# Four row buffers for the expert gathers, two shared halves issued behind the first gathers, and block additions at the end

### What does this kernel compute?

```python
topk_idx, topk_w = _gate(x, gate_w, gate_bias)      # 4 of 32 experts for each token
out = _moe(x, topk_idx, topk_w, w1, w2, w3)
shared = jax.nn.silu(x @ shared_gate) * (x @ shared_up) @ shared_down
...
buf = jnp.zeros((E, CAP, H), x.dtype).at[flat_e, slot].set(x_rep, mode='drop')   # 128 rows an expert
h = jax.nn.silu(jnp.einsum('ech,ehf->ecf', buf, w1)) * jnp.einsum('ech,ehf->ecf', buf, w3)
ob = jnp.einsum('ecf,efh->ech', h, w2)
y = ob[flat_e, jnp.minimum(slot, CAP - 1)]
...
return (y.reshape(n, K, H) * topk_w[:, :, None]).sum(1)
```

### Which lines change?

There are four row buffers in place of two, and a gather goes out as soon as the rows of the expert four before it have been read. GpSimd makes six halves of the shared product before the first gathers (five before), then issues four gathers (two before), then makes the last two halves. ScalarE's order of the last halves is fitted to that. At the end, the rank buffers are added in blocks of four tiles, placed between the PSUM additions of the shared product, and the result is stored in four transfers of 4, 2, 1 and 1 tiles (eight of one tile before). Some semaphores are merged so that there are enough for the two further buffers.

```diff
-    BEFORE_ROWS = 5
+    BEFORE_ROWS = 6
+    LOGITS, PLACES, TABLE = 1, 2, 2
+    XE = 4
...
-        xe = sb("xe", [P, 2, DX])
+        xe = sb("xe", [P, XE, DX])
...
-                pool.indirect_dma_start(xe[:, e % 2, :], None, xtab, bass.IndirectOffsetOnAxis(ap=idx[:, e:e + 1], axis=0),
-                                        bounds_check=N, oob_is_err=False).then_inc(xe_loaded[e % 2], 16)
+                pool.indirect_dma_start(xe[:, e % XE, :], None, xtab, bass.IndirectOffsetOnAxis(ap=idx[:, e:e + 1], axis=0),
+                                        bounds_check=N, oob_is_err=False).then_inc(xe_loaded[e % XE], 16)
...
-            gather(0)
-            gather(1)
+            for e in range(XE):
+                gather(e)
             for n in range(BEFORE_ROWS, 2 * CC):
                 shared_half(pool, n, False)
             for e in range(E + 2):
-                if e + 2 < E:
+                if e + XE < E:
                     pool.wait_ge(xe_used, e + 1)
-                    gather(e + 2)
+                    gather(e + XE)
                 if e >= 2:
                     scatter(e - 2)
...
+            shared_high(2 * CC - 3)
             gate(2 * CC - 2)
             gate(2 * CC - 1)
             w13_high(0, 0, 32)
             up(2 * CC - 2)
             up(2 * CC - 1)
-            shared_high(2 * CC - 3)
+            shared_high(2 * CC - 2)
             rows_high(0, 0)
             w13_high(1, 1, 32)
+            shared_high(2 * CC - 1)
             rows_high(1, 1)
-            shared_high(2 * CC - 2)
-            shared_high(2 * CC - 1)
...
-            for t in range(T):
-                sp.wait_ge(combined, (t + 1) * PAR)
-                sp.dma_start(o[t], xres[:, t, :]).then_inc(out_stored, 16)
+            sp.wait_ge(combined, 3)
+            store(0, 4)
+            sp.wait_ge(combined, 4)
+            store(4, 6)
+            sp.wait_ge(s_added, 7)
+            store(6, 7)
+            sp.wait_ge(s_added, 8)
+            store(7, 8)
...
-            for t in range(T):
-                down_added(t)
-                if t >= 3:
-                    combine(t - 3)
-            for t in range(T - 3, T):
-                combine(t)
+            def combine(r, h, added, sums):
+                t = slice(h * T // 2, (h + 1) * T // 2)
...
+                dve.tensor_tensor(xres[:, t, :], xres[:, t, :], yb[:, t, r, :], ALU.add).then_inc(combined, 1)
+
+            down_added(0, 0)
+            down_added(1, 0)
+            combine(0, 0, 2, 0)
+            down_added(2, 1)
+            down_added(3, 1)
+            combine(0, 1, 0, 0)
+            down_added(4, 2)
+            combine(1, 0, 4, 1)
+            down_added(5, 2)
+            combine(1, 1, 6, 2)
+            down_added(6, 4)
+            down_added(7, 4)
...
-                if not (last and q >= RING - 2):
-                    turn_x(q % 2, i * 64 + 16 * (q // 2 + 2))
+                    turn_x(q % 2, (q + 2) % XE, i * 32 + 16 * ((q + 2) // XE + 1))
```

More of the change, by code:

```diff
@@ L1405, in stage_c @@
         w13_hl = [[chunks(g["split"][:, 2 * b + s, :], CC) for s in range(2)] for b in range(2)]
-        gb_loaded = sem("gb_loaded")
         w_lo = c3["w_lo"]
         consts = sem("c_consts")
-        logits = sem("logits")
-        score_ready = sem("score_ready")
+        biased_ready = sem("biased_ready")
+        route_mm = sem("route_mm")
         r_steps = sem("r_steps")
@@ L1415, in stage_c @@
         rows_stored = sem("rows_stored")
-        pos_done = sem("pos_done")
         hot_ready = sem("hot_ready")
-        table = sem("table")
         sg_proj = sem("sg_proj")
@@ L1427, in stage_c @@
         s_added = sem("s_added")
-        xe_loaded = [sem(f"xe_loaded{i}") for i in range(2)]
+        xe_loaded = [sem(f"xe_loaded{i}") for i in range(XE)]
         xe_turned = sem("xe_turned")
@@ L1467, in _ @@
         def _(sp):
-            sp.dma_start(gb[:, :], a["gate_bias"].to_broadcast([P, E])).then_inc(gb_loaded, 16)
+            sp.dma_start(gb[:, :], a["gate_bias"].to_broadcast([P, E])).then_inc(biased_ready, 16)
             def load13(e, q):
@@ L1487, in _ @@
             sp.dma_start(rows[:, :, D:DX], words[:, :, :]).then_inc(rows_stored, 16)
-            sp.wait_ge(table, 2)
+            sp.wait_ge(route_mm, TABLE + 2)
             load13(6, 6)
@@ L1523, in _, with store @@
                     sp.dma_start(yb[:, t, r, :], yr[:, t, r, :]).then_inc(ew_loaded[2 * r + h], 16)
-            o = out.rearrange("(t p) d -> t p d", p=P)
-            for t in range(T):
-                sp.wait_ge(combined, (t + 1) * PAR)
-                sp.dma_start(o[t], xres[:, t, :]).then_inc(out_stored, 16)
-            sp.wait_ge(out_stored, 16 * T)
+            o = out.rearrange("(t p) d -> p t d", p=P)
+            def store(t0, t1):
+                sp.dma_start(o[:, t0:t1, :], xres[:, t0:t1, :]).then_inc(out_stored, 16)
+            sp.wait_ge(combined, 3)
[6 more added lines that the diff above has]
+            store(7, 8)
+            sp.wait_ge(out_stored, 16 * 4)
         @block.gpsimd
@@ L1578, in _ @@
                 norm.high(act, t, t % 2)
-            act.wait_ge(logits, 1)
-            act.activation(score[:, :, :], LG, ACT.Sigmoid).then_inc(score_ready, 1)
+            act.wait_ge(route_mm, LOGITS)
+            act.activation(score[:, :, :], LG, ACT.Sigmoid).then_inc(biased_ready, 1)
             def gate(n):
@@ L1667, in _ @@
             st.done(dve.tensor_reduce(own[:, :], ident.rearrange("p (h e) -> p e h", h=HI), AX.X, ALU.add))
-            dve.wait_ge(gb_loaded, 16)
-            dve.wait_ge(score_ready, 1)
+            dve.wait_ge(biased_ready, 16 + 1)
             then(dve.tensor_tensor(biased[:, :, :], score[:, :, :],
@@ L1712, in _ @@
             rank = count[:, 1, :, E // 2:]
-            dve.wait_ge(pos_done, 1)
+            dve.wait_ge(route_mm, PLACES)
             then(dve.tensor_scalar(high[:, :, :], PS, -(LO - 1) / 2, ROUND, ALU.add, ALU.add))
@@ L1741, in _ @@
             for i in range(2):
-                dve.wait_ge(table, i + 1)
+                dve.wait_ge(route_mm, TABLE + i + 1)
                 then(dve.tensor_tensor(picked, TB[i], own[:, :].unsqueeze(1).to_broadcast([P, LOH, E]), ALU.mult))
@@ L1757, in rows @@
                     dve.wait_ge(y_stored[slot % 4], stored)
-                dve.tensor_copy(we[:, slot:slot + 1], xe[:, b, bass.ds(e + WT, 1)])
-                dve.tensor_scalar(ne[:, slot:slot + 1], xe[:, b, bass.ds(e + TO, 1)], float(NOWHERE), None,
+                dve.tensor_copy(we[:, slot:slot + 1], xe[:, slot % XE, bass.ds(e + WT, 1)])
+                dve.tensor_scalar(ne[:, slot:slot + 1], xe[:, slot % XE, bass.ds(e + TO, 1)], float(NOWHERE), None,
                                   ALU.add).then_inc(xe_used, 1)
@@ L1798, in _, with down_added @@
             turns = E // RING * 32
-            def down_added(t):
+            def down_added(t, sums):
                 dve.wait_ge(sd_proj, t + 1)
+                if sums:
+                    dve.wait_ge(combined, sums)
                 dve.tensor_tensor(xres[:, t, :], xres[:, t, :], pb[down_bank(t)][:, :], ALU.add).then_inc(s_added, 1)
[L1804 to L1811, removed]
-            for t in range(T):
-                down_added(t)
-                if t >= 3:
-                    combine(t - 3)
-            for t in range(T - 3, T):
-                combine(t)
+            def combine(r, h, added, sums):
+                t = slice(h * T // 2, (h + 1) * T // 2)
+                dve.wait_ge(ew_loaded[2 * r + h], turns + 16)
+                if added:
+                    dve.wait_ge(s_added, added)
+                if sums:
+                    dve.wait_ge(combined, sums)
+                dve.tensor_tensor(xres[:, t, :], xres[:, t, :], yb[:, t, r, :], ALU.add).then_inc(combined, 1)
[11 more added lines that the diff above has]
+            down_added(7, 4)
         @block.tensor
@@ L1841, in _ @@
                                     lambda s, c: w["gw"][s][:, c, :], range(CC))
-            ins.then_inc(logits, 1)
+            ins.then_inc(route_mm, 1)
             for n in (1, 2):
@@ L1853, in _ @@
                                     start=(u == 0), stop=(u == t))
-            ins.then_inc(pos_done, 1)
+            ins.then_inc(route_mm, 1)
             gate_up(1, 3)
@@ L1865, in _ @@
                                     start=(t == 0), stop=(t == T - 1))
-                ins.then_inc(table, 1)
+                ins.then_inc(route_mm, 1)
             for m in range(2):
@@ L1876, in down, with turn_x @@
                               lambda s, c: w["sd"][s][:, c, :], range(CC)).then_inc(sd_proj, 1)
-            def turn_x(b, loads):
-                pe.wait_ge(xe_loaded[b], loads)
+            def turn_x(b, x, loads):
+                pe.wait_ge(xe_loaded[x], loads)
                 for c in range(CC):
-                    ins = pe.transpose(pb[b][:, c * P:(c + 1) * P], xe[:, b, c * P:(c + 1) * P], ident)
```

(5 more changed lines are left out.)

### What did one profiled run look like?

One profiled execution on the slowest core, in us unless ns is written; L12 is line 12 of the kernel. 1 busy time (PEld: TensorE's weight loads), 2 busy tenths in 40 slices (PEclk: granted clock), 3 DMA queues, 4 the chain that ended last, 5 costly groups with the idle time before them and its releaser, 6 DMA issues. The chain is left out here.

```text
span 1216.2 us, 21775 instructions
## 1 busy us (share of the span) xinstructions
PE 1112.5 (91%) x8140; PEld 620.7 (51%) x8140; DVE 746.2 (61%) x1343; ACT 567.2 (47%) x823; POOL 434.5 (36%) x357
## 2 busy tenths in 40 slices
PE   6799999999999999899999899999988957788897
PEld 3345555555555555445445445444544455566663
DVE  5745677676776777737536635743777754545555
ACT  6655565555655554226315414512633334545550
POOL 2002333333333345347405703811532434343441
PEclk9999999999999999999999999999999979889999
DMA  7001111111010150079702801520103378779635
GB/s 313 1 18 36 34 34 52 34 52 34 34 52 34 50 157 1 10 229 295 203 1 93 251 4 52 184 77 0 36 1 123 99 260 287 291 260 314 230 57 208
DMA packets 40005, 136.84 MB, mean 113 GB/s; under 512 B 9810, under 2 KB 10066, under 8 KB 32786
## 3 DMA queue, kind: packets, MB, share of 16 engines
q1 hardware_dynamic: 32786, 124.45, 30.7%
q0 software_dynamic: 7168, 11.69, 3.6%
HBM read 125.22 MB, written 17.04 MB: 117 GB/s over the span
## 5 line engine op out<-in xcount | busy, mean ns | idle before, releaser
L89 PE MATMUL psum<-xT_hi,split 128*128 128x512 f16 x768 | 233.8, 381 | 10.8 <-PEq L843 4.8
L409 POOL TENSOR_TENSOR ksb<-fneg,ksb 128x512 f16<-128x512 f32 x64 | 74.1, 1158 | 281.4 <-ACT ksb L465 281.4
L89 PE MATMUL psum<-xT_lo,split 128*128 128x512 f16 x384 | 146.1, 381 | 0.0
L189 POOL TENSOR_TENSOR split<-stage,split 128x512 f16<-128x512 f32 x56 | 65.5, 1195 | 204.4 <-ACT split L231 186.8
L89 PEld LDWEIGHTS psum<-xT_hi,split 128*128 128x128 f16 (+1 forms) x768 | 75.3, 98 | 102.4 <-issue 11.5
L89 PE MATMUL psum<-Wk_hi,c_hi 128*128 128x512 f16 x256 | 98.8, 386 | 10.4 <-ACT Wk_hi L441 8.9
L89 PEld LDWEIGHTS psum<-xeT,split 128*128 128x128 f16 x1536 | 92.8, 101 | 21.9 <-issue 21.3
L89 PE MATMUL psum<-Wk_hi,c_lo 128*128 128x512 f16 x256 | 98.6, 385 | 0.0
L89 PE MATMUL psum<-Wk_lo,c_hi 128*128 128x512 f16 x256 | 97.3, 384 | 0.0
L89 PE MATMUL psum<-Wv_hi,c_lo 128*128 128x512 f16 x256 | 97.1, 379 | 0.0
L89 PE MATMUL psum<-Wv_hi,c_hi 128*128 128x512 f16 x256 | 97.1, 379 | 0.0
(11 more groups left out here) (247 smaller groups left out, 2387.0 us busy)
## 6 DMA issues: line engine op xcount, KB each, us to landing
craw<-in_ctx SPq DMA_DIRECT2D x32, 512.0 KB, 3.2
w_sb<-in_w SPq DMA_DIRECT2D x16, 1024.0 KB, 7.1
stage<-in_w SPq DMA_DIRECT2D x12, 1024.0 KB, 4.9
stage<-in_qk_codes SPq DMA_DIRECT2D x16, 512.0 KB, 4.7
stage<-in_qk_scales SPq DMA_DIRECT2D x64, 128.0 KB, 5.1
w_sb<-in_w SPq DMA_DIRECT2D x16, 512.0 KB, 7.1
stage<-in_w SPq DMA_DIRECT2D x12, 512.0 KB, 5.9
stage<-in_v_codes SPq DMA_DIRECT2D x4, 1024.0 KB, 5.6
```

The source lines that it names most:

```text
L89: ins = pe.matmul(out, lhs(a, c), rhs(b, c), start=(k == 0), stop=(k == len(passes) - 1))
L189: ins = eng.tensor_tensor(*(ap[:, i:min(i + PIECE, flat[0].shape[1])] for ap in flat), op)
L409: pool.tensor_tensor(ksb[:, par, 1, t, :], fneg[:, t, :], ksb[:, par, 0, t, :], ALU.subtract).then_inc(k_lo, 1)
```

### How fast was the old version?

| what | before |
|---|---|
| time, median of three runs (range) | 1218.36 us (1216.07 to 1219.12) |
| the profiled execution's own time | 1217.92 us |
| its span | 1216.2 us |
| mean granted TensorE clock | 0.978 |
| TensorE busy | 1112.5 us (91%) |
| VectorE busy | 746.2 us (61%) |
| ScalarE busy | 567.2 us (47%) |
| GpSimd busy | 434.5 us (36%) |
| gathers of rows on the chain that ended last | 7% of the span |
| transfers over the span | 136.84 MB, mean 113 GB/s |

### What happened to the run time?

Run time went down by 5.0%.

| what | before | after |
|---|---|---|
| time, median (range, 4 runs each, same comparison) | 1217.21 us (1215.50 to 1219.12) | 1155.80 us (1154.01 to 1157.43) |
| ratio, 95% interval | | 0.9495 (0.9473 to 0.9517) |
| span of the profiled execution | 1216.2 us | 1155.7 us |
| mean granted TensorE clock | 0.978 | 0.991 |
| gathers on the chain that ended last | 7% of the span | none shown |

What follows compares the result with a forecast made beforehand. The prediction took TensorE in the expert loop as the bound, held up by two row buffers. Its terms, 42.4 + 3 - 7 + 3 + 4 = 45 us of gain, gave 1173 us, range 1160 to 1188.

Steps and rivals of the forecast that it cites:

- The direction: Whole kernel: the change makes it faster, chance 0.95; same 0.02, slower 0.03.
- the stage: Expert loop: TensorE is the engine everything else feeds, and two row buffers hold it up.
- The waits for gathered rows go: Expert loop, TensorE's four transposes per expert: nearly all of 42.4 us idle time goes with four buffers.
- a ring of two lets a gather start only when the rows two experts back have been read: Expert loop: gather e+2 starts only once expert e's rows are read, and needs some 6 to 7 us to land.
- 7 us of the gain are lost again, since the weights' transfers need longer than TensorE: Expert loop: weights need 5.4 us an expert at about 345 GB/s against 4.85 us; 13 us at most, 7 taken off.
- A higher granted clock gives 3 us: TensorE: fewer gaps may raise the granted clock, 0.96 and 0.89 before, for 3 us.
- The start gives 3 us beyond the waits: Before the loop: two shared-product halves behind the first four gathers let gathers 2 and 3 land earlier, 3 us added.
- The end gives 4 us: After the last PSUM addition: eight additions, 5.68 us, leave the path and one store stays; 4 us counted.

### Why was the prediction wrong in size?

The direction and the stage were right. The time lies outside the range because two terms of the sum were mis-sized: the clock was put at 3 us and gave about 14, and the transfers of the weights were to cost 7 us of the gain and cost none of it. The reason given for the waits was not the right one either.

- *The waits for gathered rows go (42.4 us forecast).* This held. TensorE's idle time in the loop fell from 42.7 to 1.8 us, and nearly every expert takes the 4.85 us that one without a wait had taken before. This is the main cause of the gain: with the ring put back to two buffers in the changed kernel it took 1207.4 us instead of 1155.8 us.
- *Why they were there: a ring of two lets a gather start only when the rows two experts back have been read.* This step failed. Of 28 gathers of the loop, one waited for its buffer; 27 stood behind a scatter in GpSimd's in-order queue, which waited for its own rows. The buffers of these 27 had been free for 4.33 us or more when the gather left; in one example it was 4.3 us, and TensorE then waited 3.1 us. With two buffers and the scatter merely moved one expert later, the kernel took 1178.1 instead of 1207.4 us: more than half of what four buffers bring over two (29.3 of 51.6 us). Four buffers do not remove that hold; they start the gather two experts earlier, so that it no longer matters. That is why the number held although the reason did not. They also allow what two cannot, four gathers out before the last shared halves.
- *7 us of the gain are lost again, since the weights' transfers need longer than TensorE.* This term was wrong; nothing was lost. It took 345 GB/s as the full rate, by dividing 288 to 293 GB/s by busy shares of 0.86 and 0.83. The changed kernel moved 408 GB/s over 40 us at a share of 1.03, with TensorE busy for the whole 40 us. So the share was no measure of the room left. HBM Reference, a page of the Trainium skill, in its section Specifications (TRN2), gives about 425 GB/s for a core that streams alone. The 408 GB/s of this trace are in line with that. The weights did land later, 11.1 instead of 5.4 us after the issue for the up weights into their main buffer (1000 to 1080 us). But TensorE did not wait for them: the 1.8 us for which it was still idle in the loop were one wait for VectorE. The weights are loaded eight experts ahead; that this is the reason was not tested.
- *A higher granted clock gives 3 us.* The mechanism was right and the size was far off: the up products, down products and transposes of the loop took 14.2 us less (170.6 instead of 184.8 us, summed). Nearly all of that stood behind six of the 17 waits for a gather. Behind one of 4.39 us the four down matmuls had taken 3.62 us instead of 1.88, at a granted clock of 0.50. The size could have been seen before: two stretches of the kernel before, 1000 to 1040 and 1080 to 1120 us, have 32.49 us busy at a granted clock of 0.96 and 33.79 us at 0.89. By an estimate (busy time times what the clock lacks of 1.00) they lose 5.0 us to the clock, and they are only 80 of the loop's 214 us. That the clock follows the gaps was shown with two buffers and idle time filled with needless matmuls: the down matmuls fell from 646 to 593 ns. The Trainium skill's page TensorE: Matmul & The Clock Gate, section HAM oscillation — how this bites in real kernels, tells of a loop whose wait for data in each pass makes the next pass start at half rate. The trace of the kernel before agrees behind those six waits and not behind the other eleven.
- *The start gives 3 us beyond the waits.* With the old start and four buffers the kernel took 1169.5 us, so the start is worth 13.7 us. Nearly all of it is one wait of 12.6 us (12.1 us in the kernel before) and the slow matmuls behind it, which the terms for the waits and the clock count already; nothing beyond them shows.
- *The end gives 4 us.* Measured 5.4 us: from the start of the last PSUM addition to the end 3.3 instead of 8.7 us.

In sum, 42.4 + 3 - 7 + 3 + 4 = 45 was forecast; the traces have 40.9 of idle time, 14.2 of shorter matmuls, 2.7 of overlap between groups of matmuls that the waits had cut, and 5.4 at the end, 63.2 us, less the 2.8 us by which the loop began later in this execution.

### What carries over to other kernels?

When a ring of buffers seems too short, look at what let each transfer go: if its buffer had long been free, the transfer is held by its neighbour in an in-order queue, and swapping the two costs no memory. When a change takes waits of several microseconds away from TensorE, add the matmuls that run at the lower clock behind them, row by row, to the gain. Don't turn a transfer share into a ceiling by division; here the weights landed later and the time did not suffer.

### What did the runs show of the hardware?

One core's transfers moved 408 GB/s for 40 us, while a share of 0.86 had gone with 288 GB/s in the kernel before. The clock didn't fall with every wait: with two buffers and the gather ahead of the scatter, nine waits of 0.55 to 2.49 us were left in the loop, and the granted clock was 1.00 from 987 us on, with down matmuls of 593 and 595 ns. In the kernel before, the transposes took 1.12 and 1.11 us behind waits of 3.11 and 4.39 us, but 0.66 us, the time at the full clock, behind one of 3.15 us.
